# Last layer in units of 1024 tokens, stages without loops, and another order in a convolution block

## Chip, cores and metric

The kernel runs on one core of a Trainium2 chip. The metric is the device time of one execution in microseconds (us). Five engines run side by side and meet only at semaphores: TensorE (PE, matrix products into PSUM banks), VectorE (DVE), ScalarE (ACT), GpSimd (POOL) and SyncE (SP, which here issues all DMA transfers).

## The reference

The input is 16 images of 64 x 64 pixels with 96 channels. Layer 0 is a convolution block, layer 1 an attention in the frequency domain and a small network in low precision:

```python
x = x + _L0_conv_ref(_gn(x), ...)      # group norm, upsample x2, 96->384, polynomial, 384->96, low-pass, every 2nd pixel
t = _to_tokens(x)                      # (16, 4096, 96)
t = t + _L1_attn_ref(_ln_t(t), ...)    # norm, 96->192, relu, FFT over tokens, diagonal product, relu, inverse FFT, 192->96
t = t + _L1_ffn_ref(_ln_t(t), ...)

def _qlinear(x, W, b):                 # in _L1_ffn_ref; q_mul: 5 exponent, 2 mantissa bits, q_acc: 5 and 10
    y = q_acc(jnp.einsum('bsk,nk->bsn', q_mul(x), q_mul(W)))
    return q_acc(y + q_mul(b))
h = jax.nn.relu(_qlinear(x, W1, b1))   # 96 -> 384
y = _qlinear(h, W2, b2)                # 384 -> 96
```

## The kernel before

Four stages run one after the other, with a barrier between them. Images are taken in 8 pairs. Each stage has its own queues written out by hand: for every engine a function `step` or `image` lists what it does in one step, and semaphores tie them. In the middle of a stage this list stands in a hardware loop (`Fori`): all that the loop's body contains is in memory once, and the engine branches back after each iteration. The first and the last step or image stand outside as straight code.

*Convolution* (`conv_layer`, names with c_). An image is 24 blocks. PE's list for block i (in `image` of the tensor queue) is: widening of block i (L481, L482, L486, nine products that use all 128 columns of PE), narrowing of block i-1 (L500, 36 products; each uses 64 of PE's columns), upsampling, and at most one "fill". Upsampling has two parts: `columns_up` in even blocks (L469, for block i+2; products of 64 rows of PE) and `rows_up` in odd blocks of a pair's second image (L459, for the next pair; 64 rows too). A fill is work for the way down: `columns_down` (L513, 64 columns of PE) or `rows_down` (L524, 64 columns), which a table spreads over the blocks:

```python
DOWN_AT = {12 + x: x for x in range(ND - 2)} | {NB - 1: ND - 2, NB + 1: ND - 1}   # ND = 12, NB = 24
ROWS_AT = {6 + f: f for f in range(NR)}                                            # NR = 6
```

So fills stand in blocks 6 to 21 and 23, and in block 1 of the next image; the first image has no rows_down. In turn ACT normalises what upsampling gives (L623) and forms the linear part (L631), POOL splits the normalised values into a high and a low part (L397, L399), and DVE multiplies (L730) and empties narrowing and fills. The loop here runs over three double pairs on every engine.

*Row stage* (`attention_rows`, r_): 128 steps of 512 tokens: normalise, transpose, project, Fourier transform along rows. PE, ACT, DVE and SP have a loop of three iterations of 32 steps, POOL one of four. *Column stage* (`attention_columns`, m_): Fourier transform along columns, product, inverse; a loop of three iterations of 30 steps, the last 30 steps are straight code.

*Last layer* (`finish`, f_). A unit n is 1024 tokens; it is worked on in two steps i = 2n and 2n+1 of 512 tokens. There are 64 units, 16 in an iteration. Per unit: PE returns the rows from the frequency domain and adds the residual (`back`, L1768), ACT copies this out (`keep_back`, L1842), DVE takes statistics (L1901) and moments of the layer norm, POOL the root (L1724), DVE normalises (L1932). Then for each step: PE transposes (L1779), ACT copies the tokens as 8-bit floats (L1849), PE widens into three banks (L1790), ACT copies to 16-bit (L1855), DVE adds the bias and clips (L1940), DVE casts two thirds of the hidden layer and ACT one third to 8-bit floats (L1951, L1862), PE narrows (L1803), ACT copies (L1868), DVE adds the bias (L1959), POOL adds the result to the residual (L1731), SP stores. ACT's third of the cast stands in the same step as the copy whose bias it needs, and DVE's final bias one step later.

## Time and profile before

| | |
|---|---|
| median of 3 runs | 3379.52 us (3374.97 to 3385.45) |
| profiled execution | 3385.56 us, span 3383.2 us, 111889 instructions |
| busy | PE 3072.7 (91%), DVE 2165.4 (64%), ACT 1987.7 (59%), POOL 1236.0 (37%) |

The page's 40 slices of 84.6 us each show the stages:

```profile
PE   6999999999999999999999879997899998777776
PEld 5888888888888888888888746664788887333333
DVE  3645646546546546456455457775777776899998
ACT  3555555545555545555555335564667675688887
POOL 4524424324334334344233245553000000455565
PEclk9999999999999999999999979998999999899999
DMA  2434544454355265255434577665866662967652
```

Each digit is a tenth of the slice in which the engine was busy. The convolution fills the first 22 to 23 slices, then come the row stage, from slice 28 on the column stage (POOL has nothing there) and from slice 34 on the last layer. A busy share is an average, and an engine with a full share may still hold small gaps; what sets the pace has to be read from each stage. In the chain of waits, followed back from the last instruction, the lines are:

```profile
DVE f_xh L1932 3%; DVE f_st L1901 2%; DVE f_z L1940 2%; DVE f_h L1951 2%; DVE f_z L1959 1%; PE f_po L1768 0%; ACT f_y L1855 0%; DVE f_apart L1910 0%; DVE f_within L1919 0%; DVE f_between L1917 0%; DMA f_b2f<-in_L_ffn_b 0%; PE f_pm L1790 0%; POOL f_tn L1731 0%; DVE f_total L1909 0%; PE f_pt L1779 0%
```

### The profile page before, as it was taken

The page shows a single profiled execution, that of the slowest core. Times are in us where ns is not written, and L with a number is a line of the kernel's source. Part 1 is how long each engine was busy: PE and PEld are TensorE (multiplying, and loading weights), DVE is VectorE, ACT ScalarE, POOL GpSimd, SP SyncE. Part 2 cuts the span into 40 slices and gives each one's busy share as a digit, 9 for nine tenths or more (in the row PEclk, how much of TensorE's full clock was granted, in tenths as well). Part 3 has the DMA queues.
Part 4 walks back from the last instruction along what each step waited for, and adds up shares of the span by engine and source line. Part 5 has one row for each costly group of instructions (what it writes and reads, how often), then busy time and mean ns, then how long its engine had stood idle before and what let it go on. Part 6 is the DMA issues. An engine that isn't in the chain of part 4 may idle for free. (4 is left out here: it accounts for less than half of the span.)

```text
span 3383.2 us, 111889 instructions
## 1 busy us (share of the span) xinstructions
PE 3072.7 (91%) x41592; PEld 2433.3 (72%) x41592; DVE 2165.4 (64%) x6071; ACT 1987.7 (59%) x3233; POOL 1236.0 (37%) x1789
## 2 busy tenths in 40 slices
PE   6999999999999999999999879997899998777776
PEld 5888888888888888888888746664788887333333
DVE  3645646546546546456455457775777776899998
ACT  3555555545555545555555335564667675688887
POOL 4524424324334334344233245553000000455565
PEclk9999999999999999999999979998999999899999
DMA  2434544454355265255434577665866662967652
GB/s 86 70 58 96 83 76 95 66 82 101 55 98 102 45 107 88 52 103 83 70 55 73 88 252 203 199 196 140 191 151 161 156 159 86 247 148 162 154 125 60
DMA packets 369614, 391.05 MB, mean 116 GB/s; under 512 B 193606, under 2 KB 333994, under 8 KB 368810
## 3 DMA queue, kind: packets, MB, share of 16 engines
q1 hardware_dynamic: 369066, 383.77, 52.9%
q8 instruction: 341, 5.59, 0.7%
q14 instruction: 207, 1.70, 0.2%
HBM read 220.09 MB, written 163.58 MB: 113 GB/s over the span
## 5 line engine op out<-in xcount | busy, mean ns | idle before, releaser
L631 ACT ACTIVATE c_lin<-c_ph,c_coef 128x384 f32<-128x384 f32 x1152 | 720.1, 670 | 614.4 <-PE c_ph L486 611.0
L730 DVE TENSOR_TENSOR c_s<-c_lin,c_ph 128x384 f32<-128x384 f32 x1152 | 638.3, 554 | 523.0 <-ACT c_lin L631 516.8
L500 PE MATMUL c_pv<-c_w,c_s 128*64 128x96 f32 x13824 | 657.3, 249 | 0.0
L500 PEld LDWEIGHTS c_pv<-c_w,c_s 128*64 128x64 f32 x13824 | 585.1, 137 | 96.2 <-issue 96.0
L397 POOL CAST c_x_hi<-c_xn 96x384 fp32r<-96x384 f32 x384 | 193.2, 503 | 1116.0 <-ACT c_xn L623 1112.2
L481 PE MATMUL c_ph<-c_x_hi,c_w_hi 97*128 97x384 f32 x1152 | 429.9, 373 | 9.8 <-issue 8.3
L623 ACT ACTIVATE c_xn<-c_px,c_shift,c_rstd 96x384 f32<-96x384 f32 x384 | 254.5, 663 | 271.4 <-PE c_px L469 269.9
L399 POOL TENSOR_TENSOR c_x_lo<-c_xn,c_x_hi 96x384 fp32r<-96x384 f32 x384 | 386.8, 1007 | 30.8
L486 PE MATMUL c_ph<-c_x_lo,c_w_hi 97*128 97x384 f32 x1152 | 390.9, 339 | 0.8 <-issue 0.7
L482 PE MATMUL c_ph<-c_x_hi,c_w_lo 97*128 97x384 f32 x1152 | 388.4, 337 | 0.0
L481 PEld LDWEIGHTS c_ph<-c_x_hi,c_w_hi 97*128 97x128 f32 x1152 | 217.3, 189 | 145.9 <-issue 121.1
L1731 POOL TENSOR_TENSOR f_tn<-f_tn,f_z 128x384 f32<-128x384 f32 x128 | 165.4, 1292 | 206.7 <-DVE f_z L1959 206.7
L1333 PE MATMUL m_px<-fwd,m_a 128*128 128x128 f32 x1584 | 204.9, 281 | 37.2 <-DVE m_rb L1488 26.0
L750 DVE COPY c_u<-c_pe 128x384 f32<-128x384 f32 x192 | 107.1, 558 | 198.4 <-PE c_pe L513 189.2
L513 PE MATMUL c_pe<-c_v,c_down_w 128*64 128x192 f32 x2304 | 226.5, 331 | 3.3 <-issue 2.2
L1333 PEld LDWEIGHTS m_px<-fwd,m_a 128*128 128x128 f32 x1584 | 193.8, 195 | 43.7 <-issue 39.0
L482 PEld LDWEIGHTS c_ph<-c_x_hi,c_w_lo 97*128 97x128 f32 x1152 | 218.5, 190 | 0.0
L486 PEld LDWEIGHTS c_ph<-c_x_lo,c_w_hi 97*128 97x128 f32 x1152 | 217.7, 189 | 0.6 <-POOL c_x_lo L399 0.6
L739 DVE TENSOR_TENSOR c_v<-c_pv,c_const_v 128x288 f32<-128x288 f32 x384 | 173.7, 452 | 41.6 <-PE c_pv L500 41.6
L1713 POOL MEMSET f_power<- 128x8 f32 x1 | 0.1, 110 | 536.7 <-POOLq L1192 536.7
L997 PE MATMUL r_ph<-r_w,r_tt 97*128 97x192 f32 x1024 | 192.4, 332 | 0.0
L1855 ACT ACTIVATE f_y<-f_pm 128x1536 f16<-128x1536 f32 x128 | 184.6, 1442 | 9.6 <-PE f_pm L1790 9.6
(143 smaller groups left out, 5297.2 us busy)
## 6 DMA issues: line engine op xcount, KB each, us to landing
rows<-r_seg SPq DMA_DIRECT2D x256, 192.0 KB, 2.9
zt<-c_u SPq DMA_DIRECT2D x384, 96.0 KB, 2.3
c_z<-zt SPq DMA_DIRECT2D x96, 384.0 KB, 7.1
m_a<-rows SPq DMA_DIRECT2D x96, 288.0 KB, 5.3
c_xl<-in_x SPq DMA_DIRECT2D x32, 768.0 KB, 5.0
c_res<-in_x SPq DMA_DIRECT2D x96, 256.0 KB, 4.2
t<-c_res SPq DMA_DIRECT2D x96, 256.0 KB, 3.1
r_t<-t SPq DMA_DIRECT2D x32, 768.0 KB, 4.8
```

The lines of the kernel that those rows point to most:

```text
L397: nc.gpsimd.tensor_copy(x_hi[0:C, i % XS, :], xn[0:C, i % 2, :]).then_inc(hi_ready, 1)
L399: nc.gpsimd.tensor_tensor(x_lo[0:C, i % XS, :], xn[0:C, i % 2, :], x_hi[0:C, i % XS, :].bitcast(F32), ALU.subtract).then_inc(lo_ready, 1)
L481: nc.tensor.matmul(out, w1_hi[:, chunk], x_hi[:, i % XS, :], start=True, stop=False)
L482: nc.tensor.matmul(out, w1_lo[:, chunk], x_hi[:, i % XS, :], start=False, stop=False)
L486: nc.tensor.matmul(out, w1_hi[:, chunk], x_lo[:, i % XS, :], start=False, stop=True).then_inc(h_full, 1)
L500: last = nc.tensor.matmul(pv[SIDE * half:SIDE * (half + 1), i % 2, C * j:C * (j + 1)], s[:, i % 2, m, at:at + SIDE], w2[:, m, :], start=(m ...
L513: last = nc.tensor.matmul(pe_[SIDE * (r % 2):SIDE * (r % 2 + 1), to:to + 2 * C], down_w[:, n, :], v[:, at:at + 2, j, :], start=(j == GRID ...
L623: nc.scalar.activation(xn[0:C, i % 2, :], px[0:C, i % 2, 0:BN], ACT.Identity, bias=shift[:, par, b:b + 1], scale=rstd[:, par, b:b + 1]).th ...
L631: nc.scalar.activation(lin[:, m, :], ph[:, m, 0:BN], ACT.Identity, bias=coef[:, m, 1:2], scale=coef[:, m, 2:3]).then_inc(lin_ready, 1)
L730: nc.vector.tensor_tensor(s[:, i % 2, m, :], lin[:, m, :], ph[:, m, 0:BN], ALU.mult).then_inc(h_free, 1)
L997: last = nc.tensor.matmul(ph[:, i % 2, j // 2, at:at + CH], tt[:, i % 2, 128 * j:128 * (j + 1)], w1[:, :], start=True, stop=True)
L1333: last = nc.tensor.matmul(px[:, c % 2, bank, col:col + 128], a[:, slot(at), 128 * u:128 * (u + 1)], fwd[:, at, :], start=True, stop=True)
```

## The change

There are three parts. In a convolution block PE's list has the upsampling last, behind the fill. POOL's list of the convolution stage, and all lists of the row and the column stage, are written out without loops. In the last layer every list goes by units of 1024 tokens: the bias, cast, tokens, final bias, residual and roots are one instruction (or three) over twice the size, the moments are formed for two units at once, and the queues run further ahead: returns 8 units ahead, statistics 7, normalisation 3, the final bias 2 units behind. ACT's third of the cast stands a step behind, beside the next unit's copy. The bias works in place. This stage keeps its loop.

```diff
@@ conv_layer, tensor queue, image
                     elif not first:
                         narrow(base - 1, NB - 1, False)
-                    if i % 2 == 0 and (i + 2 < NB or b == 0 or more):
-                        pe.wait_ge(up_free, base + i + 2)
...
-                            columns_up(b, par, i // 2 + 1)
...
-                        rows_up(i // 2, px)
                     if b and more and i in GN_AT:
...
                             rows_down(n + ago, x)
                         last = fill
+                    if i % 2 == 0 and (i + 2 < NB or b == 0 or more):
+                        pe.wait_ge(up_free, base + i + 2)
...
+                            columns_up(b, par, i // 2 + 1)
...
+                        rows_up(i // 2, px)
@@ conv_layer, gpsimd queue
-            all_images(pool, image)
+            all_images(pool, image, False)
@@ attention_rows, tensor queue (likewise act, dve, sp; pool over PAIRS // U; attention_columns on every engine)
-            with pe.Fori(0, PAIRS // U - 1) as q:
+            for q in range(PAIRS // U - 1):
                 for i in range(1, NS + 1):
                     step(q, i, True)
@@ finish
-    NS = 2 * UNITS
+    TWO = UNITS // 2
+    BACK, NORM = 8, 3
-        y1 = sb("y1", [128, 2, HM, TOK], F16)
-        z1 = sb("z1", [128, 2, HM, TOK], F16)
+        y1 = sb("y1", [128, 2, HM, 2, TOK], F16)
@@ finish, gpsimd queue
+            def step(q, n, more):
+                if n > 1:
+                    residual(q, n - 2)
+                if n % 2 and there(n + 5, more):
+                    root(q, (n + 5) // 2)
@@ finish, tensor queue
+            def widen(q, n, b):
+                pe.wait_ge(t_free, UNITS * q + n + 2)
+                pe.wait_ge(m_free, 2 * (UNITS * q + n) + b + 1)
+                pe.sem_inc(begun, 1)
                 for m in range(HM):
-                    last = nc.tensor.matmul(pm[:, m, :], w1[:, 128 * m:128 * (m + 1)], xq[:, i % 2, :],
+                    last = nc.tensor.matmul(pm[:, m, :], w1[:, 128 * m:128 * (m + 1)], xq[:, n % 2, b, :],
                                             start=True, stop=True)
...
+            def step(q, n, more):
+                if there(n, more):
+                    widen(q, n, 1)
+                if there(n + 2, more):
+                    transpose(q, n + 2)
...
+                if there(n + BACK, more):
+                    back(q, n + BACK)
@@ finish, scalar queue
+            def step(q, n, more):
+                if there(n, more):
+                    accumulate1(q, n, 0)
+                if n > 1 and there(n - 2, more):
+                    accumulate2(q, n - 2, 1)
+                if there(n + 1, more):
+                    keep_tokens(q, n + 1)
+                if n and there(n - 1, more):
+                    last_chunk(q, n - 1)
+                if there(n, more):
+                    accumulate1(q, n, 1)
+                if n and there(n - 1, more):
+                    accumulate2(q, n - 1, 0)
+                if there(n + BACK - 1, more):
+                    keep_back(q, n + BACK - 1)
@@ finish, vector queue
-                    ins = nc.vector.tensor_scalar(z1[:, i % 2, m, :], y1[:, i % 2, m, :], b1q[:, m:m + 1], 0.0,
-                                                  ALU.add, ALU.max)
+                    last = nc.vector.tensor_scalar(y1[:, n % 2, m, :, :], y1[:, n % 2, m, :, :], b1q[:, m:m + 1], 0.0,
+                                                   ALU.add, ALU.max)
...
+            def step(q, n, more):
+                ready = n % 2 and there(n + 5, more)
+                if there(n, more):
+                    bias1(q, n)
+                if there(n + NORM, more):
+                    for b in range(2):
+                        normalise(q, n + NORM, b)
+                if n > 1 and there(n - 2, more):
+                    bias2(q, n - 2)
+                if there(n, more):
+                    quantise(q, n)
+                for stage in range(LN_STEPS):
+                    if ready:
+                        moments(q, (n + 5) // 2, stage)
+                    if stage < 2 and there(n + BACK - 1, more):
+                        stats(q, n + BACK - 1, stage)
```

`there(n, more)` is true for units that exist. PE's order in a convolution block that has both parts, before, from its narrowing (first row) to the next widening; c_px is written by upsampling, c_pe by a fill:

```order
L500 MATMUL c_pv<-c_w2,c_s 64x96 x18
L469 MATMUL c_px<-c_up,c_y1b 96x96 x8
L524 MATMUL c_pe<-c_z,c_down_h 64x512 x2
L481 MATMUL c_ph<-c_x_hi,c_w1_hi 128x384
L482 MATMUL c_ph<-c_x_hi,c_w1_lo 128x384
```

and the same place now:

```order
L508 MATMUL c_pv<-c_w2,c_s 64x96 x18
L532 MATMUL c_pe<-c_z,c_down_h 64x512 x2
L477 MATMUL c_px<-c_up,c_y1b 96x96 x8
L489 MATMUL c_ph<-c_x_hi,c_w1_hi 128x384
L490 MATMUL c_ph<-c_x_hi,c_w1_lo 128x384
```

Fill and upsampling have changed places; nothing else has. DVE's order in the loop of the last layer before, one unit from the statistics of its first half (f_xh normalised, f_z with the bias, f_h cast):

```order
L1901 BN_STATS f_st<-f_tn 128x6 x4
L1940 TENSOR_SCALAR f_z<-f_y,f_b1q 128x512 x3
L1932 TENSOR_SCALAR f_xh<-f_tn,f_mean,f_rstd 128x96 x4
L1959 TENSOR_TENSOR f_z<-f_y,f_b2q 128x384
L1951 CAST f_h<-f_z 128x1024
L1901 BN_STATS f_st<-f_tn 128x6 x4
L1909 TENSOR_TENSOR f_total<-f_st 128x8
L1940 TENSOR_SCALAR f_z<-f_y,f_b1q 128x512
L1917 SCALAR_TENSOR_TENSOR f_between<-f_apart 128x8
L1940 TENSOR_SCALAR f_z<-f_y,f_b1q 128x512
L1940 TENSOR_SCALAR f_z<-f_y,f_b1q 128x512
L1932 TENSOR_SCALAR f_xh<-f_tn,f_mean,f_rstd 128x96 x4
```

and now, one unit without moments and the beginning of one with them:

```order
L1980 TENSOR_SCALAR f_y<-f_y,f_b1q 128x1024 x3
L1969 TENSOR_SCALAR f_xh<-f_tn,f_mean,f_rstd 128x96 x8
L2000 TENSOR_TENSOR f_z<-f_y,f_b2q 128x768
L1991 CAST f_h<-f_y 128x2048
L1935 BN_STATS f_st<-f_tn 128x6 x8
L1980 TENSOR_SCALAR f_y<-f_y,f_b1q 128x1024 x3
L1969 TENSOR_SCALAR f_xh<-f_tn,f_mean,f_rstd 128x96 x8
L2000 TENSOR_TENSOR f_z<-f_y,f_b2q 128x768
L1991 CAST f_h<-f_y 128x2048
L1943 TENSOR_TENSOR f_total<-f_st 128x16
```

The moments have left the bias and stand between the statistics, once in two units. PE's order in the same loop, from one widening of a second half to the next (f_pm widening, f_pt transposes, f_pn narrowing, f_po return):

```order
L1809 MATMUL f_pm<-f_xq,f_w 128x512 x3
L1798 MATMUL f_pt<-f_ident,f_xh 96x128 x4
L1798 MATMUL f_pt<-f_ident,f_xh 96x128 x4
L1822 MATMUL f_pn<-f_w,f_h 128x96 x12
L1809 MATMUL f_pm<-f_xq,f_w 128x512 x3
L1822 MATMUL f_pn<-f_w,f_h 128x96 x12
L1785 MATMUL f_po<-f_cols,f_row_back 64x384 x4
L1785 MATMUL f_po<-f_t,f_ident 64x384 x4
```

The return stands between a widening and the next; before it stood between transposes and narrowing.

## Rows read from the trace of the kernel before

**Rows 1.** Busy us of each engine in two stretches; then TensorE clock, DMA share, GB/s.
```profile
200.00:1900.00 1700.00, 1688.49 (x25855) 1417.87 (x25856) 931.73 (x1897) 894.79 (x1518) 649.58 (x822) 1.00 0.46 81
2920.00:3015.00 95.00, 70.46 (x702) 36.24 (x702) 94.31 (x431) 84.29 (x119) 55.65 (x40) 1.00 0.86 198
```

**Rows 2.** Timeline (start, us, engine, line, operation): PE, first product of five blocks.
```profile
1255.40 0.45 PE L481 MATMUL c_ph<-c_x_hi,c_w_hi 97*128 97x384 f32 x1
...
1259.68 0.44 PE L481 MATMUL c_ph<-c_x_hi,c_w_hi 97*128 97x384 f32 x1
...
1263.09 0.45 PE L481 MATMUL c_ph<-c_x_hi,c_w_hi 97*128 97x384 f32 x1
...
1268.37 0.44 PE L481 MATMUL c_ph<-c_x_hi,c_w_hi 97*128 97x384 f32 x1
...
1272.63 0.45 PE L481 MATMUL c_ph<-c_x_hi,c_w_hi 97*128 97x384 f32 x1
```

**Rows 3.** Timeline, ACT in the row stage: second, third and 127th copy of projections.
```profile
1985.84 0.81 ACT L1051 ACTIVATE r_h<-r_ph 128x768 f32<-128x768 f32 x1 [0.71 <-PE r_ph L997]
...
1988.52 0.81 ACT L1051 ACTIVATE r_h<-r_ph 128x768 f32<-128x768 f32 x1 [0.47 <-PE r_ph L997]
...
2340.75 0.81 ACT L1051 ACTIVATE r_h<-r_ph 128x768 f32<-128x768 f32 x1 [0.48 <-PE r_ph L997]
```

**Rows 4.** Timeline, ACT in the column stage: the same step of three successive iterations.
```profile
2531.84 0.67 ACT L1415 ACTIVATE m_e<-m_px,m_ib,m_i 128x384 f32<-128x384 f32 x1
...
2655.32 0.67 ACT L1415 ACTIVATE m_e<-m_px,m_ib,m_i 128x384 f32<-128x384 f32 x1
...
2773.93 0.67 ACT L1415 ACTIVATE m_e<-m_px,m_ib,m_i 128x384 f32<-128x384 f32 x1
```

**Rows 5.** Timeline, DVE in the last layer.
```profile
3214.15 0.72 DVE L1901 BATCH_NORM_STATS2 f_st<-f_tn 128x6 f32<-128x96 f32 x4
3214.80 0.87 DVE L1940 TENSOR_SCALAR f_z<-f_y,f_b1q 128x512 f16<-128x512 f16 x3
3215.59 1.04 DVE L1932 TENSOR_SCALAR f_xh<-f_tn,f_mean,f_rstd 128x96 f32<-128x96 f32 x4
3216.55 0.34 DVE L1959 TENSOR_TENSOR f_z<-f_y,f_b2q 128x384 f16<-128x384 f16 x1
3216.82 0.68 DVE L1951 CAST f_h<-f_z 128x1024 fp8e5<-128x1024 f16 x1
3217.42 0.72 DVE L1901 BATCH_NORM_STATS2 f_st<-f_tn 128x6 f32<-128x96 f32 x4
3218.18 0.17 DVE L1909 TENSOR_TENSOR f_total<-f_st 128x8 f32<-128x8 f32 x1
...
3219.59 1.04 DVE L1932 TENSOR_SCALAR f_xh<-f_tn,f_mean,f_rstd 128x96 f32<-128x96 f32 x4
```

**Rows 6.** Timeline, ACT in the last layer.
```profile
3216.32 0.79 ACT L1842 ACTIVATE f_tn<-f_po 128x768 f32<-128x768 f32 x1
3217.01 1.44 ACT L1855 ACTIVATE f_y<-f_pm 128x1536 f16<-128x1536 f32 x1
3218.35 0.59 ACT L1849 ACTIVATE f_xq<-f_pt 96x512 fp8e5<-96x512 f32 x1
3219.49 0.49 ACT L1868 ACTIVATE f_y<-f_pn 128x384 f16<-128x384 f32 x1 [0.56 <-PE f_pn L1803]
3219.88 0.62 ACT L1862 ACTIVATE f_h<-f_z 128x512 fp8e5<-128x512 f16 x1
3220.40 1.44 ACT L1855 ACTIVATE f_y<-f_pm 128x1536 f16<-128x1536 f32 x1
```

**Rows 7.** Timeline, start of the last layer: second and third return, first bias.
```profile
2885.70 1.56 PE L1768 MATMUL f_po<-f_cols,f_row_back 64*64 64x384 f32 x8 [1.08 <-ACT f_tn L1842]
...
2889.66 1.56 PE L1768 MATMUL f_po<-f_cols,f_row_back 64*64 64x384 f32 x8 [1.12 <-ACT f_tn L1842]
...
2900.62 0.35 DVE L1940 TENSOR_SCALAR f_z<-f_y,f_b1q 128x512 f16<-128x512 f16 x1 [4.97 <-ACT f_y L1855]
```

More of the change, by code:

```diff
@@ L243, in conv_layer, with all_images, pairs @@
         x_pair = x.rearrange("(p b) h w c -> p (b h) (w c)", b=2)
-        def all_images(engine, image):
+        def all_images(engine, image, looped=True):
             for b in range(2):
                 image(0, b, 0, b == 0, True)
-            with engine.Fori(0, PAIRS // 2 - 1) as q:
-                for j in range(2):
-                    for b in range(2):
-                        image(2 * q + 1 + j, b, (1 + j) % 2, False, True)
+            def pairs(p, par):
+                for b in range(2):
+                    image(p, b, par, False, True)
+            if looped:
+                with engine.Fori(0, PAIRS // 2 - 1) as q:
+                    for j in range(2):
+                        pairs(2 * q + 1 + j, (1 + j) % 2)
+            else:
+                for p in range(1, PAIRS - 1):
+                    pairs(p, p % 2)
             for b in range(2):
@@ L966, in moments @@
                 pool.sem_inc(begun, 1)
-            with pool.Fori(0, PAIRS // U) as q:
+            for q in range(PAIRS // U):
                 for n in range(UNITS):
@@ L1025, in _ @@
             step(0, 0, True)
-            with pe.Fori(0, PAIRS // U - 1) as q:
+            for q in range(PAIRS // U - 1):
                 for i in range(1, NS + 1):
@@ L1072, in _ @@
             step(0, 0, True)
-            with act.Fori(0, PAIRS // U - 1) as q:
+            for q in range(PAIRS // U - 1):
                 for i in range(1, NS + 1):
@@ L1145, in _ @@
             step(0, 0, True)
-            with dve.Fori(0, PAIRS // U - 1) as q:
+            for q in range(PAIRS // U - 1):
                 for i in range(1, NS + 1):
@@ L1289, in _ @@
                 load_next(0, G)
-            with sp.Fori(0, PAIRS // U - 1) as it:
+            for it in range(PAIRS // U - 1):
                 for G in range(2, GROUPS_ + 2):
@@ L1309, in everywhere @@
                 step(0, c, True, True)
-            with engine.Fori(0, PAIRS // U - 1) as it:
+            for it in range(PAIRS // U - 1):
                 for c in range(AHEAD, AHEAD + STEPS):
@@ L1652, in finish, with everywhere, body, there @@
         place = lambda n: ((2 * n // UNITS) % U, n // 2 % PARTS, n % 2)
+        def everywhere(step):
+            def body(engine):
+                for n in range(2):
+                    step(0, n, True)
+                with engine.Fori(0, PAIRS // U - 1) as q:
+                    for n in range(2, UNITS + 2):
+                        step(q, n, True)
+                for n in range(2, UNITS + 2):
+                    step(PAIRS // U - 1, n, False)
+            return body
+        def there(n, more):
+            return n >= 0 and (n < UNITS or more)
         block = ctx.enter_context(nc.Block())
@@ L1820, in _ @@
             transpose(0, 0)
-            step(0, 0, True)
-            with pe.Fori(0, PAIRS // U - 1) as q:
-                for i in range(1, NS + 1):
-                    step(q, i, True)
-            for i in range(1, NS):
-                step(PAIRS // U - 1, i, False)
-            narrow(PAIRS // U - 1, NS - 1)
+            for n in range(5, 7):
+                back(0, n)
+            widen(0, 0, 0)
+            transpose(0, 1)
+            back(0, 7)
+            everywhere(step)(pe)
         @block.scalar
@@ L1871, in step @@
-            def step(q, i, more):
-                accumulate1(q, i)
-                if i + 1 < NS or more:
-                    keep_tokens(q, i + 1)
-                if i:
-                    accumulate2(q, i - 1)
-                last_chunk(q, i)
-                if i % 2 and (i // 2 + 4 < UNITS or more):
-                    keep_back(q, i // 2 + 4)
-            for n in range(4):
+                nc.scalar.activation(xq[:, n % 2, :, :], pt[0:C, :, :], ACT.Copy, saturate=False).then_inc(t_free, 1)
@@ L1883, in _ @@
+            for n in range(5):
                 keep_back(0, n)
             keep_tokens(0, 0)
-            step(0, 0, True)
-            with act.Fori(0, PAIRS // U - 1) as q:
-                for i in range(1, NS + 1):
-                    step(q, i, True)
-            for i in range(1, NS):
-                step(PAIRS // U - 1, i, False)
-            accumulate2(PAIRS // U - 1, NS - 1)
+            for n in range(5, 7):
+                keep_back(0, n)
+            everywhere(step)(act)
         @block.vector
@@ L1900, in stats, with moments @@
                 for w_ in range(TR_W):
-                    last = nc.vector.bn_stats(st[:, n % 2, TR_W * b + w_, :, :], tn[:, u, part, j, b, C * w_:C * (w_ + 1)])
+                    one = STATS * (n % 2) + TR_W * b + w_
+                    last = nc.vector.bn_stats(st[:, n // 2 % 2, one, :, :], tn[:, u, part, j, b, C * w_:C * (w_ + 1)])
                 last.then_inc(stats_ready, 1)
-            def moments(q, n, k):
-                each = st[:, n % 2, :, :, :]
-                if k == 0:
-                    dve.wait_ge(stats_ready, 2 * (UNITS * q + n + 1))
+            def moments(q, k, stage):
+                each = st[:, k % 2, :, :, :]
+                if stage == 0:
+                    dve.wait_ge(stats_ready, 4 * (TWO * q + k + 1))
                     nc.vector.tensor_tensor(total[:, :], each[:, :, 0, 1], each[:, :, 1, 1], ALU.add)
@@ L1983, in _ @@
+            dve.sem_inc(z2_ready, 2)
             dve.wait_ge(loaded, 16 * len(PRE))
```

247 lines of the change are left out of this document (111 added, 136 removed).

## The prediction

> **What bounds the kernel now.** I read the 40 slices first: TensorE is full through more than half of the span, then three shorter stages follow. The busy time by stretch says who sets each pace. In the convolution PE is busy 1688.49 of 1700 us and DVE and ACT little more than half, so PE's issue order is the clock there. In the last layer DVE is busy 94.31 of 95 us, ACT 84.29, PE 70.46, POOL 55.65 [rows 1]. The chain of waits agrees: its share of named work is nearly all DVE lines of the last layer. Next I read the timeline of PE over five convolution blocks, for what one block costs with and without its extra parts [rows 2]. For the row and column stages I followed one instruction that comes once per step and looked for steps longer than the rest [rows 3, 4]. For the last layer I read one unit of DVE and of ACT, instruction by instruction, by start times: busy times overlap by some 0.08 us, so the distance between two starts is what an instruction costs [rows 5, 6].
>
> **Part 1, the order in a convolution block.** Blocks begin with the widening at 1255.40, 1259.68, 1263.09, 1268.37 and 1272.63. The block at 1255.40 has upsampling and no fill: 4.28 us. The next has neither: 3.41. The one at 1263.09 has both: 5.28. The last has a fill alone: 4.26 [rows 2]. If parts simply added up, a block with both would cost 4.28 + 4.26 - 3.41 = 5.13; it costs 0.15 more. The narrowing ahead of a fill uses the same halves of PE's columns as the fill does; upsampling uses halves of the rows, the widening the whole array. With upsampling between narrowing and fill there are three changes of shape in the block, with the fill first there are two; a block with one part alone has one or two. So one change is worth about 0.15, and the new order saves it in each block that has both. These are, by the fill table: even blocks 6 to 20, 8 per image, 128; and, on the second image of a pair that has a successor, blocks 1, 7, 9, ... 19 with the row part of upsampling, 8 x 7 = 56; less 3 even blocks of the first image, which has no row fills: 181. 181 x 0.15 = **27 us**. Bounds: nothing (the excess may belong to the pair, in whatever order) and 0.25 x 181 = 45; I take the middle value because it is what the rows show in one pair of additions.
>
> The Trainium skill, TensorEngine Tiling (Array Packing), section Key Properties, says that changing the tiling mode drains TensorE. By it each change has a price whoever stands on either side, which gives the whole 27; without it the excess might stay and the sum would be 0. The trace's 0.15 agrees, but it cannot separate which of the changes costs it.
>
> What the move delays: ACT's normalisation for block i+2 now waits until the end of block i. That is already so in the block at 1255.40, which ends with upsampling, and the block behind it is the shortest of all, 3.41 us; POOL's split and the widening of i+2 come one block later. I cost it at nothing; without that cover it would be up to the length of the fill, about 0.9 us per block. POOL without its loop in this stage: POOL idles most of the time in the convolution (649.58 busy of 1700), PE keeps its loop and its own pause, so 0; bounds 0 and 4 us.
>
> **Part 2, no loops in the row and column stages.** In the row stage one step is 2.68 us. From the second step (1985.84) to the 127th (2340.75) there are 125 steps, 335.0 us at that pace; the rows give 354.91 [rows 3]. So **19.9 us** go in pauses where an iteration ends. In the column stage, an iteration of 30 steps takes 123.48 us across a loop's end (2531.84 to 2655.32) and 118.61 across the last exit, where code runs straight on (2655.32 to 2773.93) [rows 4]. The stage has two such ends: 2 x 4.87 = **9.7 us**. Straight-line code is priced by the same rows: the last 30 steps of either stage are straight already and run at the unchanged pace, with the same number of instructions to bring in. What may be late next is DMA, mostly six or seven tenths busy in these slices; without the pauses it has 5% more to do per time. I take the full sum, 29.6; bounds 15 and 32.
>
> **Part 3, the last layer.** One unit before, two halves of 512 tokens, is 3214.15 to 3219.59 plus the normalisation, sum and cast of the second half: 5.44 + 0.96 + 0.27 + 0.60 = 7.27 us [rows 5]. After it:
> - normalisation, 8 instructions, 2 x 0.96 = 1.92; statistics, 8, 2 x 0.65 = 1.30: the same.
> - bias of the hidden layer: three of 1024 instead of six of 512. 512 elements cost 0.79 / 3 = 0.26. A normalisation instruction of 96 elements costs 0.24, so most of 0.26 looks fixed; bounds 0.28 and 0.53, I take 0.40 as the middle. 3 x 0.40 = 1.20, was 1.59.
> - final bias, one of 768: the seven small instructions of 8 elements take 1.41 - 3 x 0.27 = 0.60, so 0.08 is fixed in each; 0.54 - 0.08 = 0.46, was 0.54.
> - cast, one of 2048: 1.20 - 0.08 = 1.12, was 1.20.
> - the seven small ones once per two units, a little longer: 0.32, was 0.60. The 0.11 wait ahead of them (0.76 from the statistics' start to them, against 0.65) goes: the statistics they need are now a step old.
>
> Sum 6.32, and 0.08 for the new waits: 6.40. Bounds: 6.0 and 6.8. The Trainium skill, VectorE: DVE Perf Modes, section on the errata, prices an SBUF instruction at 58 cycles plus elements by the mode's factor; an estimate from it for a merged pair of bias instructions saves 0.06 us, not 0.13, and the unit would be 6.61. The rows differ from the page (0.26 measured, 0.19 by that formula), and where they differ I go by the rows.
>
> Is DVE still what all wait for? ACT per unit: two copies of the hidden layer 2 x 1.34, two of the output 2 x 0.39, the return 0.69, tokens at most 2 x 0.49 (0.59 busy less the overlap), the last chunk at most 2 x 0.52: 6.17 at most [rows 6]. PE is 70.46 / 95 x 7.27 = 5.4. I walked the waits once round: cast of n (4.7 us after its unit's start), narrowing, output copy, return, hidden copy of n+2, output copy, tokens, last chunk, second hidden copy, bias of n+2: some 11.8 us for two units of 12.8. So DVE leads, with 1 us to spare. POOL has half as many roots of double size and half as many additions of double size, inside its 59%. Two iterations' ends stay in this stage as they were.
>
> The start grows: the first bias is at 2900.62, behind four returns, the first of which come 3.96 us apart [rows 7]. Now it stands behind seven, with three roots and three normalisations: five returns until 2901, two at a quicker pace, transposes, widening and two copies give 2912, 11.6 later. From there 63 units at 0.87 less: 54.8 - 11.6 = 43.2. At the end the last seven units lack statistics and go by ACT, at about 5.9 (3 us better), the last unit drains more slowly through a POOL addition of double size (2 us worse). **44 us**, bounds 18 and 60.
>
> **Sum.** 27 + 29.6 + 44 = 101. The profiled execution took 3385.56 us (span 3383.2); minus 101 is 3285. It lies 6 us above the median of the runs, 3379.52, so in the medians' terms I say 3278.5.
>
> **Rivals.**
> - *The excess of 0.15 belongs to the pair, not the order.* For it: no row shows a fill ahead of upsampling. Against: each part alone adds up cleanly. 3305.
> - *Bias by elements.* Merged instructions cost as much as the pairs; a unit is 6.8. For it: at the cast's pace, 0.60 - 0.08 for 1024 elements, 512 are 0.26 already. Against: nothing would then be left for the fixed part, which every other instruction has. 63 x 0.4: 3303.
> - *The change does not remove the pauses*, since code that never repeats must be brought in too. Against: the straight last iterations. 3308.
> - *Slower: ACT and PE in turns.* There is one set of banks for the hidden layer. PE's queue holds the return of n+8 ahead of the second widening, and that return waits for ACT's last copy of the step. If ACT has to wait out half of PE's 5.4 us, its unit is 8.9: 63 x 1.63 = 103 lost, 12 at the start, less 57 from the other parts: 3437. It decides from 8.0 us per unit. Against: in my walk each widening ends before ACT is free.
>
> **How the numbers follow.** Forecast as worked out 0.54; order gives nothing 0.16; bias by elements 0.13; both of these (3330) 0.05; pauses stay 0.05; nothing of the net is left (within 0.3%) 0.02; slower 0.05. 0.3% is about what a measurement of this kernel tells from no change. The likeliest is 3278. The low end takes the short bias, where ACT at 6.17 becomes the pace (63 x 0.23 = 14): 3262. The high end takes one rival and part of another: 3318. Faster 0.93.
>
> **What would show it.** Right: blocks with both parts at 5.13 in the new profile, and those with one part at 4.26 to 4.28; row steps all 2.68 and no stretch of low PE inside rows and columns; the bias of 1024 near 0.40 apart, bias to bias 6.4, DVE without idle time. Wrong: DVE waiting for ACT's copies in the last layer, ACT's copies waiting for the widening, blocks with both still at 5.28, or steps of 5 us and more in the row stage.

## The result and the profile after

The changed kernel takes 3329.69 us in the median of 4 runs (3322.83 to 3333.02), the kernel before 3377.24 in the runs beside them (3368.42 to 3385.45). The ratio is 0.9857, 95% interval 0.9827 to 0.9887. It is faster by 47.5 us, where 101 were forecast: 3329.69 lies above the range's high end, 3318. The profiled executions stand further apart, 3383.2 against 3321.0 us of span, since the one before was the slowest of its runs and the one after the quickest of its own. So stages are compared in the profiles, and totals by the ratios.

The busy share of the vector engine in the page's 40 slices, after:

```profile
DVE  3645645545546546556455547775777776899997
```

It looks as before: DVE has 8 and 9 tenths or more in the last slices, and nothing of what went wrong is to be seen. Each stage has to be read by itself. The next rows give for one line per stage the shortest, median and longest duration (ns) and the first and last start. Before:

```profile
L524 PE MATMUL c_pe<-c_z,c_down_h x384: 590/594/1116, 191.8 to 1957.0; 96*64 96x512 f32 x192
...
L1051 ACT ACTIVATE r_h<-r_ph x128: 811/812/813, 1983.5 to 2343.1; 128x768 f32<-128x768 f32 x128
...
L1371 PE MATMUL m_pq<-m_g,back x528: 326/326/430, 2394.0 to 2864.7; 128*128 128x192 f32 x176
...
L1768 PE MATMUL f_po<-f_cols,f_row_back x512: 482/533/900, 2881.8 to 3341.4; 64*64 64x384 f32 x171
```

and after:

```profile
L532 PE MATMUL c_pe<-c_z,c_down_h x384: 590/594/1116, 189.8 to 1936.5; 96*64 96x512 f32 x192
...
L1059 ACT ACTIVATE r_h<-r_ph x128: 811/811/813, 1963.4 to 2303.3; 128x768 f32<-128x768 f32 x128
...
L1379 PE MATMUL m_pq<-m_g,back x528: 322/326/430, 2355.1 to 2813.6; 128*128 128x192 f32 x176
...
L1785 PE MATMUL f_po<-f_cols,f_row_back x512: 482/504/899, 2830.0 to 3254.1; 64*64 64x384 f32 x171
```

| stretch of the profile | before | after | change | forecast |
|---|---|---|---|---|
| to the convolution's last fill | 1957.0 | 1936.5 | -20.5 | -27 |
| row stage, first to last copy | 359.6 | 339.9 | -19.7 | -19.9 |
| end of the row stage to the last m_pq | 521.6 | 510.3 | -11.3 | -9.7 |
| last layer, first return to the end of the span | 501.4 | 491.0 | -10.4 | -44 |

In this pair of profiles three parts came nearly as worked out; the last layer fell short by 34 us of its 44. The rows add up to 62 us, 14 more than the medians differ by, so they tell better where time went than how much. The vector engine there, two units after the change (start, us, engine, line, operation; columns as in [rows 5]):

```profile
3210.13 1.37 DVE L1980 TENSOR_SCALAR f_y<-f_y,f_b1q 128x1024 f16<-128x1024 f16 x3
3211.42 2.00 DVE L1969 TENSOR_SCALAR f_xh<-f_tn,f_mean,f_rstd 128x96 f32<-128x96 f32 x8
3213.33 0.55 DVE L2000 TENSOR_TENSOR f_z<-f_y,f_b2q 128x768 f16<-128x768 f16 x1
3213.80 1.21 DVE L1991 CAST f_h<-f_y 128x2048 fp8e5<-128x2048 f16 x1
3214.94 1.66 DVE L1943 TENSOR_TENSOR f_total<-f_st 128x16 f32<-128x16 f32 x1
...
3218.31 1.27 DVE L1980 TENSOR_SCALAR f_y<-f_y,f_b1q 128x1024 f16<-128x1024 f16 x3
3219.50 2.00 DVE L1969 TENSOR_SCALAR f_xh<-f_tn,f_mean,f_rstd 128x96 f32<-128x96 f32 x8
...
3224.30 1.36 DVE L1980 TENSOR_SCALAR f_y<-f_y,f_b1q 128x1024 f16<-128x1024 f16 x3
```

and GpSimd over the same stretch (L1754 adds the result to the residual, L1747 is the root), where a bracket gives the idle time before:

```profile
3213.96 2.59 POOL L1754 TENSOR_TENSOR f_tn<-f_tn,f_z 128x768 f32<-128x768 f32 x1 [3.54 <-DVE f_z L2000]
3218.47 3.09 POOL L1747 TENSOR_TENSOR f_rstd<-f_var,f_power 128x16 f32<-128x16 f32 x1 [1.92 <-DVE f_var L1955]
3222.04 2.56 POOL L1754 TENSOR_TENSOR f_tn<-f_tn,f_z 128x768 f32<-128x768 f32 x1 [0.49 <-DVE f_z L2000]
```

Biases start 8.18 and 5.99 us apart in turn, 14.17 for two units, where 12.8 were forecast and 14.54 were taken before. In the long one stands f_total, an addition of 16 elements. With 8 elements it took 0.17 us before [rows 5]; here it takes 1.66. It ends at 3216.60, and GpSimd's residual addition ends at 3213.96 + 2.59 = 3216.55. Of the 32 additions f_total in the trace 27 are so long; beyond 0.17 they hold 40 us, and each ends 0.04 to 0.05 us behind an addition of GpSimd. This time is booked as *busy*: no wait, no idle time and no releaser is shown. Before, GpSimd's addition had half the size:

```profile
3216.97 1.30 POOL L1731 TENSOR_TENSOR f_tn<-f_tn,f_z 128x384 f32<-128x384 f32 x1 [0.30 <-DVE f_z L1959]
```

Four statistics (3217.42 to 3218.07) covered nearly all of it up to its end at 3218.27, and f_total came to its last 0.09 us.

### The profile page after: what moved, and what is told of

The parts are those of the page before. It is cut to its first block and busy times, and to the rows that moved or that the text cites. A ratio compares the mean times of both kernels' runs of the same rounds, so it can differ in the third digit from the quotient of the medians.

```text
span 3321.0 us, 108299 instructions
## 1 busy us (share of the span) xinstructions
PE 3041.6 (92%) x41592; PEld 2440.5 (73%) x41592; DVE 2141.0 (64%) x5527; ACT 1965.8 (59%) x3105; POOL 1221.3 (37%) x1693
## 5 line engine op out<-in xcount | busy, mean ns | idle before, releaser
L1754 POOL TENSOR_TENSOR f_tn<-f_tn,f_z 128x768 f32<-128x768 f32 x64 | 163.3, 2552 | 141.9 <-DVE f_z L2000 141.9
L1882 ACT ACTIVATE f_y<-f_pm 128x1536 f16<-128x1536 f32 x128 | 185.7, 1451 | 19.4 <-issue 12.2
L521 PEld LDWEIGHTS c_pe<-c_v,c_down_w 128*64 128x64 f32 x2304 | 153.8, 137 | 15.7 <-issue 1.3
```

Of the source, the lines that this page charges most:

```text
L521: last = nc.tensor.matmul(pe_[SIDE * (r % 2):SIDE * (r % 2 + 1), to:to + 2 * C], down_w[:, n, :], v[:, at:at + 2, j, :], start=(j == GRID ...
```

## The experiments

**Where f_total stands.** Theory 1: f_total is held until GpSimd's addition has ended. Theory 2: it is long by itself. Theory 3: a ring of engines sets the pace anyway.

```diff
@@ finish, vector queue, step: both statistics groups first
+                for b in range(2):
+                    if there(n + BACK - 1, more):
+                        stats(q, n + BACK - 1, b)
                 for stage in range(LN_STEPS):
                     if ready:
                         moments(q, (n + 5) // 2, stage)
-                    if stage < 2 and there(n + BACK - 1, more):
-                        stats(q, n + BACK - 1, stage)
```

> The changed kernel with one edit: in a vector step of the last layer both statistics groups of the unit are issued first and the three groups of moments after them, so that the two-input addition f_total stands about 2.4 us behind the cast's start instead of 1.1 us. All work is kept. Theory 1 (f_total, a vector instruction with two inputs in SBUF, is held until GpSimd's residual addition of 2.56 us has ended): its 1.66 us falls to about 0.3 to 0.4, the pair of units from 14.17 to about 12.9 us, the last layer by about 31 x 1.25 = 39 us; the time about 3290 us, ratio to the kernel before about 0.974. Theory 2 (f_total is long because it waits for its own engine's statistics or because 16 rows of two halves are slow to read, wherever it stands): it stays at 1.6 us, pair 14.2, ratio 0.985. Theory 3 (the ring of TensorE, ScalarE and VectorE sets the pace of 7.09 us and f_total only fills a gap): f_total gets short, but another vector instruction waits as long, pair 14.2, ratio 0.985.

Measured: ratio 0.9796 (0.9781 to 0.9811). The same pieces of DVE, then of POOL, in this run:

```profile
3200.33 1.22 DVE L1991 CAST f_h<-f_y 128x2048 fp8e5<-128x2048 f16 x1
3201.47 1.36 DVE L1935 BATCH_NORM_STATS2 f_st<-f_tn 128x6 f32<-128x96 f32 x8
3202.75 0.33 DVE L1943 TENSOR_TENSOR f_total<-f_st 128x16 f32<-128x16 f32 x1
...
3203.11 0.17 DVE L1945 TENSOR_TENSOR f_inner<-f_st 128x16 f32<-128x16 f32 x1
3203.43 0.17 DVE L1951 SCALAR_TENSOR_TENSOR f_between<-f_apart 128x16 f32<-128x16 f32 x1
...
3200.49 2.56 POOL L1754 TENSOR_TENSOR f_tn<-f_tn,f_z 128x768 f32<-128x768 f32 x1 [3.54 <-DVE f_z L2000]
```

f_total is 0.33 long and ends at 3203.08, GpSimd at 3203.05: theories 2 and 3 fall. But the pair is 13.52, not 12.9, and the ratio misses 0.974. The statistics that had stood between the groups of moments had covered the time from one group to the next; now f_between starts 0.32 us behind f_inner instead of 0.10, and later groups likewise. This order pays for part of what it frees.

Half way, with the first group of moments between the two statistics groups:

```diff
@@ finish, vector queue, step
+                if there(n + BACK - 1, more):
+                    stats(q, n + BACK - 1, 0)
+                if ready:
+                    moments(q, (n + 5) // 2, 0)
+                if there(n + BACK - 1, more):
+                    stats(q, n + BACK - 1, 1)
-                for stage in range(LN_STEPS):
+                for stage in range(1, LN_STEPS):
```

> The changed kernel with the first group of moments between the two statistics groups, so that f_total starts some 1.8 us behind the cast's start. All work is kept. Theory 1 (held until GpSimd's addition ends): f_total about 1.0 us, half way between the 1.66 us of the changed kernel and the 0.3 us expected with it after both; pair about 13.5 us, about 20 us off the changed kernel. Theory 2 (long by itself): 1.66 us and no gain. Theory 3 (the ring sets the pace): shorter f_total, pair still 14.2 us.

Measured in one run, DVE, then POOL:

```profile
3195.53 0.97 DVE L1943 TENSOR_TENSOR f_total<-f_st 128x16 f32<-128x16 f32 x1
...
3193.90 2.56 POOL L1754 TENSOR_TENSOR f_tn<-f_tn,f_z 128x768 f32<-128x768 f32 x1 [3.54 <-DVE f_z L2000]
```

f_total takes 0.97 us (3195.53 to 3196.50; GpSimd until 3196.46), the pair 13.93 us. The hold follows the place: 1.66, 0.97, 0.33. The pair falls by less than the hold does, for the reason above.

**How long GpSimd's addition is**, at an unchanged order. This kernel leaves out the second half of the final sum:

```diff
@@ finish, gpsimd queue, residual
-                at = tn[:, u, part, j, :, :].rearrange("p b (w c) -> p (b w) c", c=C)
-                nc.gpsimd.tensor_tensor(at, at, z2[:, n % 2, :, :], ALU.add)
+                at = tn[:, u, part, j, 0, :].rearrange("p (w c) -> p w c", c=C)
+                nc.gpsimd.tensor_tensor(at, at, z2[:, n % 2, 0:TR_W, :], ALU.add)
```

> The changed kernel, order untouched, in which GpSimd's residual addition covers only the first half of each unit's tokens (the second half of the final sum is left out), so that it takes about 1.3 us instead of 2.56. Theory 1: f_total, which starts about 1.0 us behind the start of that addition, is held for about 0.3 us (0.3 to 0.45 long instead of 1.66), pair about 12.9 us. Theory 2: f_total stays 1.66 us, pair 14.2. Theory 3: f_total short, pair 14.2 us.

Measured in one run: pair 13.34 us. In one unit:

```profile
3197.52 1.86 POOL L1754 TENSOR_TENSOR f_tn<-f_tn,f_z 128x384 f32<-128x384 f32 x1 [4.16 <-DVE f_z L2000]
...
3198.50 0.93 DVE L1943 TENSOR_TENSOR f_total<-f_st 128x16 f32<-128x16 f32 x1
```

f_total ends at 3199.43, GpSimd's addition at 3199.38. The end agrees again; the sizes do not: the addition took 1.86 us, not the 1.29 of the same form before, f_total 0.93 instead of the 0.3 to 0.45 expected, and the pair missed 12.9. In many other units f_total or even f_apart slipped through in 0.17 and the next one was held:

```profile
3210.70 1.21 DVE L1991 CAST f_h<-f_y 128x2048 fp8e5<-128x2048 f16 x1
3211.84 0.17 DVE L1943 TENSOR_TENSOR f_total<-f_st 128x16 f32<-128x16 f32 x1
3211.93 0.92 DVE L1944 TENSOR_TENSOR f_apart<-f_st 128x16 f32<-128x16 f32 x1
```

That looks like turns: the cast holds GpSimd off, and the first to come when it ends holds off the other. It also says that the span of GpSimd's addition includes waiting. The last additions of the traces bear this out: with no vector work beside them they take 1.64 us (768 elements, after) and 0.91 (384, before).

**Cast against GpSimd.** A version with the moments ahead of f_z (below), and in it the cast ahead of f_z too:

```diff
@@ finish, vector queue, step
+                if there(n, more):
+                    quantise(q, n)
                 if n > 1 and there(n - 2, more):
                     bias2(q, n - 2)
-                if there(n, more):
-                    quantise(q, n)
```

> The version with the moments ahead of f_z, and in it the cast ahead of f_z, so that GpSimd's residual addition no longer starts beside a cast but beside the statistics. All work is kept. In the changed kernel the addition takes 2.56 us beside a cast that has some 0.98 us to go, 1.64 us at the very end with no vector work beside it; in the run with half the elements 1.86 and 0.91. Theory X (cast and GpSimd's addition exclude each other too: the addition's span holds the rest of the cast): the addition takes 1.64 us in nearly all units. Theory Y (the addition takes 2.56 us by itself and only its last one is short for some other reason): 2.56 us. The pair of units stays at 12.8 us in both, since the vector engine sets the pace.

Measured in one run, POOL grouped by line and form from 2900 to 3280:

```profile
L1754 POOL TENSOR_TENSOR f_tn<-f_tn,f_z 128x768 f32<-128x768 f32 x57 | 93.5, 1640 | 178.2 <-DVE f_z L2000 178.2
```

Theory X holds: 1.64 us in the mean over 57. So 2.56 is 0.92 of waiting for the cast and 1.64 of addition, the 1.29 of before is 0.38 + 0.91, and the 1.86 is 0.95 + 0.91. The pair was expected at 12.8 and came out at 13.24: the bias now meets the addition's end and costs 1.51 us start to start instead of 1.29. That was missed by both theories, and it agrees with the hold. The 1.29 holds a little of it too: the first of the three bias instructions takes 0.57 where an addition ends 0.29 us behind its start and 0.47 elsewhere in the changed kernel, 0.79 in this version. Three free ones cost 1.19.

**Which instructions are held.** First one small instruction with a single input ahead of f_total:

```diff
@@ finish, vector queue, moments
                     dve.wait_ge(stats_ready, 4 * (TWO * q + k + 1))
+                    nc.vector.tensor_scalar(within[:, :], each[:, :, 0, 1], 0.5, None, ALU.mult)
```

> The changed kernel with one small vector instruction added directly ahead of f_total: 128x16 with a single input from the same statistics buffer (its result is not used). All work is kept. Theory 1 in its narrow form (only a second SBUF input is held by GpSimd's addition): the added instruction takes 0.15 to 0.2 us at the place where f_total stood for 1.66, and f_total behind it takes about 1.57 us and still ends with GpSimd's addition; pair 14.18 us as before. Theory 1 in a wide form (any small instruction behind the cast, or the first to read the statistics, is held): the added one takes about 1.6 us and f_total behind it 0.17.

Measured in one run:

```profile
3211.91 1.63 DVE L1943 TENSOR_SCALAR f_within<-f_st 128x16 f32<-128x16 f32 x1
```

f_total behind it took 0.17, and the pair 14.24. So the narrow form, by which only a second input is held, falls. The next kernel separated the wide form from a hold by kind of instruction:

```diff
@@ finish, vector queue, moments, ahead of everything else
+                if stage == 0 and k % 8 == 1:
+                    nc.vector.tensor_scalar(spare[:, 16:32], power[:, :], 0.5, None, ALU.mult)
...
+                if stage == 0 and k % 8 == 4:
+                    nc.vector.bn_stats(spare[:, 64:70], power[:, :])
```

> The changed kernel with one small vector instruction ahead of f_total that reads a constant 128x16 float buffer and waits for nothing; its form changes from pair of units to pair (result not used, all work kept). Forms: one input times a constant; times a value per partition; a two-input addition; batch-norm statistics of 16 elements; a copy; subtract and multiply by values per partition; one input with every second element. The run with the added one-input instruction showed that a second SBUF input is not needed: it was held for 1.63 us. Theory 1b (held is every form that the engine speeds up by reading over the pair it shares with GpSimd, or that has two inputs): the constant, copy, two-input and both per-partition forms take 1.4 to 1.65 us and f_total behind them 0.17; the statistics form takes about 0.15 and f_total behind it 1.5; the every-second-element form is open. Theory 1c (what is held is the first instruction that reads the statistics buffer or carries its wait): all added ones 0.1 to 0.2 us, f_total 1.5 us.

Measured in one run, the added instruction for two of the forms, addition and statistics, and f_total behind each:

```profile
2985.50 1.62 DVE L1947 TENSOR_TENSOR f_spare<-f_power 128x16 f32<-128x16 f32 x1
2987.05 0.17 DVE L1958 TENSOR_TENSOR f_total<-f_st 128x16 f32<-128x16 f32 x1
...
3004.01 0.17 DVE L1949 BATCH_NORM_STATS2 f_spare<-f_power 128x6 f32<-128x16 f32 x1
3004.09 1.53 DVE L1958 TENSOR_TENSOR f_total<-f_st 128x16 f32<-128x16 f32 x1
```

Every form but the statistics was held, for 1.60 to 1.66 us: one input times a constant, times a value per partition, with two values per partition, the addition, the copy, and the one with every second element. The statistics took 0.17 in all four of their places, and f_total behind them 1.53. In the first three places, where GpSimd has no addition yet, the forms that are held elsewhere took 0.16 to 0.22. So the hold is neither f_total's own nor that of two inputs; theory 1b has it right. The Trainium skill, SBUF — State Buffer, section SBUF: two separate sides, says that VectorE and GpSimd share one pair of ports under an exclusive lock, which a vector instruction needs in a two-port mode or with two SBUF inputs and which whoever starts first keeps for the whole instruction. The holds of 0.33 to 1.66 us, those of the cast over GpSimd, and the free statistics agree with it. One thing in the traces does not: GpSimd's root (L1747) also reads and writes SBUF, and it holds nothing. In the changed kernel 230 normalising instructions, each with two values per partition, a kind that was held above, ran wholly inside a root; they took 0.319 us in the mean, as did the 280 with no GpSimd work beside them. Here the measurement decides: what holds is the addition. The root itself seems to be kept waiting at times. It takes 2.91 us with no vector work beside it, 3.09 where it ends 0.06 us behind a normalisation, and 4.22 in the version with the cast first, where it ends 0.05 us behind that cast; with the late moments it took 2.91 beside a normalisation too. What it waits for, and why it does not hold in turn, is open.

**The moments where GpSimd rests**, around the normalisation and ahead of f_z:

```diff
@@ finish, vector queue, step
-                if there(n + NORM, more):
-                    for b in range(2):
-                        normalise(q, n + NORM, b)
+                for stage in range(LN_STEPS):
+                    if ready:
+                        moments(q, (n + 5) // 2, stage)
+                    if stage < 2 and there(n + NORM, more):
+                        normalise(q, n + NORM, stage)
...
-                for stage in range(LN_STEPS):
-                    if ready:
-                        moments(q, (n + 5) // 2, stage)
-                    if stage < 2 and there(n + BACK - 1, more):
-                        stats(q, n + BACK - 1, stage)
+                for b in range(2):
+                    if there(n + BACK - 1, more):
+                        stats(q, n + BACK - 1, b)
```

> The changed kernel with one edit: in a vector step of the last layer the three groups of moments stand around the two normalising groups, ahead of the addition f_z which releases GpSimd's residual addition, and both statistics groups stand after the cast. All work is kept. No vector instruction with two inputs in SBUF then stands beside GpSimd's addition. Theory 1 (such an instruction is held until GpSimd's ends, and that alone took the gain): f_total 0.17 us, pair of units 12.7 to 12.8 us instead of 14.18, first to last bias about 412 us instead of 450, about minus 38 us: 3290 us, ratio 0.974. Theory 3 (behind the stall stands a ring of ScalarE and TensorE that is hardly shorter): f_total 0.17, but the pair stops at 13.3 us or more with the vector engine idle in between, at most minus 24 us, ratio 0.978 or more.

Measured: ratio 0.9724 (0.9709 to 0.9739), 3295.31 us, where 3290 was expected. DVE:

```profile
3194.44 1.37 DVE L1980 TENSOR_SCALAR f_y<-f_y,f_b1q 128x1024 f16<-128x1024 f16 x3
3195.73 0.17 DVE L1943 TENSOR_TENSOR f_total<-f_st 128x16 f32<-128x16 f32 x1
...
3201.14 1.37 DVE L1980 TENSOR_SCALAR f_y<-f_y,f_b1q 128x1024 f16<-128x1024 f16 x3
...
3207.24 1.36 DVE L1980 TENSOR_SCALAR f_y<-f_y,f_b1q 128x1024 f16<-128x1024 f16 x3
```

6.70 and 6.10 us, 12.80 for the pair, as two of the forecast's units of 6.40. Part of that is luck: the forecast had 0.16 in it for new waits, which did not come, and the first bias of both units is held for 0.10 instead. None of the 32 f_total is longer than 0.25. From first to last bias it is 414.0 us instead of 450.4. Against the changed kernel the ratio is 0.9724 / 0.9857 = 0.9865, some 45 us, with an uncertainty of about 11 as the two come from different comparisons; the profiles show 36 from first to last bias.

**The other parts alone**, in the kernel before. The order in the convolution (the lines are those of the change's first part):

```diff
@@ conv_layer, tensor queue, image
-                    if i % 2 == 0 and (i + 2 < NB or b == 0 or more):
...
                             rows_down(n + ago, x)
                         last = fill
+                    if i % 2 == 0 and (i + 2 < NB or b == 0 or more):
```

> The kernel before with one edit: in a convolution block on TensorE the upsampling work stands last instead of between filling and downsampling. The changed kernel's convolution ended 20.5 us earlier and its blocks with two parts were 0.14 to 0.16 us shorter each. Theory A (each of about 160 to 180 blocks saves one change of TensorE's tile shape): minus 20 to minus 25 us, about 3355 against 3377, ratio 0.993 to 0.994, blocks 5.25 and 5.13 us. Theory B (the gain in the changed kernel came from something else in its program, such as the shorter loops of the later stages): nothing, ratio 1.000, blocks 5.39 and 5.28 us.

Ratio 0.9932 (0.9911 to 0.9953), some 23 us. Blocks of TensorE with both parts are 5.25 and 5.13 us, as in the changed kernel: theory A. This run shows that the order does it. That a change of shape is what costs the 0.15 is a reading that fits; no run separates it.

The loops of the row and column stages:

```diff
@@ attention_rows and attention_columns, every engine
-            with pe.Fori(0, PAIRS // U - 1) as q:
+            for q in range(PAIRS // U - 1):
```

> The kernel before with one edit: the loops of the row and column stages written out on all engines. Theory A (each back edge costs the refill of an engine's instructions, 1.6 to 9 us in the traces): the row stage about 20 us shorter (359.6 to 340) and the column stage about 10 us shorter, together minus 30 us, ratio 0.991, as these stages went in the changed kernel. Theory B (written out, the program streams its instructions and other steps get longer, or the later stages pay): less than 15 us, ratio above 0.995.

Ratio 0.9937 (0.9923 to 0.9951), some 21 us, a third under the 30 expected. The row stage is 342.0 us instead of 359.6. First m_e to last m_pq takes 480.3 instead of 488.4. That is 25.7 in one profile. There the last layer, whose code is the same in both, gives 4.9 back: 506.3 us from its first return to the end instead of 501.4. Its two distances between biases at the loop's ends are 13.4 and 15.8 us, before 11.1 and 11.6. Why they grew is open.

The changed last layer in the kernel before:

```diff
@@ program: finish as in the changed kernel, conv_layer, attention_rows and attention_columns as before
-    NS = 2 * UNITS
+    TWO = UNITS // 2
+    BACK, NORM = 8, 3
```

> The kernel before with the last layer of the changed kernel alone (units of 1024 tokens, final sum beside cast and statistics); convolution, row and column stage as before. In the two profiles the last layer went from 501.4 to 491.0 us, and the order in the convolution and the written-out loops alone gave ratios of 0.9932 and 0.9937. Theory A (the parts add up, and what is left of 0.9857 is the last layer's): minus 3 to minus 10 us, ratio 0.997 to 0.999. Theory B (the last layer gives more and the parts overlap): minus 15 us or more, ratio below 0.9955.

Ratio 0.9977 (0.9963 to 0.9991), 8 us, with the same 27 held f_total. The parts add up: 0.9932 x 0.9937 x 0.9977 = 0.9847, and 0.9857 was measured for all together.

**What the remaining loops cost.** On the version with the moments ahead, the last layer's loop written out, then the convolution's too:

```diff
@@ finish, every engine
-                with engine.Fori(0, PAIRS // U - 1) as q:
+                for q in range(PAIRS // U - 1):
@@ all_images (second kernel only)
-        def all_images(engine, image, looped=True):
+        def all_images(engine, image, looped=False):
```

> As the version with the moments ahead of f_z, and the loop of the last layer written out too on every engine. In the changed kernel the two back edges of this loop each lengthened one distance between two biases by 4 to 6 us. Theory A (instruction refill): both go, minus 9 to minus 11 us, ratio 0.003 below the looped version. Theory B (the excess is the change of token segments, which a written-out program has too): no gain, same ratio.

Ratio 0.9689 (0.9673 to 0.9705), 3281.88 us: theory A, with 12 us by the ratios and 13 by the medians where 9 to 11 were expected. The looped version has two distances of 10.01 and 12.20 between biases; here all but the first four and the last five are 6.1 or 6.7, and first to last bias takes 401.4 us instead of 414.0.

> As the version before, with the convolution's loop over images written out too, so that no loop is left. In the kernel before, TensorE stood idle 3.99 and 4.33 us at the two back edges of this loop and its clock was lower behind them. Theory A: both go, minus 8 to minus 14 us, ratio 0.003 to 0.004 below. Theory B (a program several times as long streams its instructions worse): the same or slower.

Ratio 0.9641 (0.9624 to 0.9657), 3269.08 us: the best version, 3.6% below the kernel before, where the changed kernel is 1.4% below. Theory A again, with 16 us by the ratios and 13 by the medians where 8 to 14 were expected. TensorE's two pauses at this loop's ends, 4.71 and 4.76 us in the version before it, are gone.

## Why the prediction was wrong

- *Part 1, one change of shape 0.15 us.* Right, and a little too large. Blocks with `columns_up` and a `rows_down` fill went from 5.28 to 5.13 as said, those with `columns_up` and `columns_down` from 5.39 to 5.25, and those with `rows_up` from 5.72 to 5.57 and from 5.84 to 5.71. The convolution gained 20.5 in the profiles and 23 alone, of 27. The 181 blocks together gave 23.3. Some was given back: the blocks with the group-norm sums, 14 in all, became 0.09 and 0.14 longer (1.6 us), and the 75 with `columns_down` alone 0.02 (1.7 us). The prediction had not looked at these.
- *Part 2, pauses at the loops' ends.* Rows: 19.9 said, 19.7 measured in the profile; 2.68 from step to step with two exceptions of 2.84 and 2.98, where "all 2.68" was said. Columns: 9.7 said, 11.3 measured with the way into the stage. The run alone gave 21, inside the bounds of 15 to 32; what the last layer gave back there was in no term.
- *Part 3.* This failed, in one term. "The seven small ones once per two units, a little longer: 0.32" puts 0.64 into a pair. The unit that has them is 2.19 longer than the other (8.18 against 5.99). Of this 1.49 is f_total's hold beside GpSimd's addition, 0.10 the hold of a bias, and 0.60 are the seven themselves. So their own cost was right, and the wait for the other engine was put at nothing. The pair without f_total's hold is 14.17 - 1.49 = 12.68; the version that avoids it has 12.80, as the bias is held in both of its units. Every other duration was right: bias 1.19 to 1.29 for three (1.20 said), f_z 0.47 (0.46), cast 1.14 (1.12), and DVE was the bound, without idle time, as said.
- *Why it was missed.* The prediction took f_total's 0.17 from [rows 5] and moved the instruction to another neighbour. It looked for waits in semaphores and queues, as if the engines met only there, and said of POOL only that its doubled work fits "inside its 59%". GpSimd did have the time to spare; what counted was which vector instruction stood beside its addition. A hint was the pair of starts, f_total at 3218.18 and GpSimd's addition from 3216.97: f_total stood at its tail. No row before showed a hold, though, so the price could not be read from it. With the change the statistics no longer stand between cast and f_total, and the addition is twice as long.
- *Start and tail.* The first bias came 25.7 us behind the stage's first return, 18.8 before: 6.9 later where 11.6 was said. After the last bias 14.9 us are left, 13.45 before: 1.5 longer, 2 said. The last distances are 5.6 to 7.4 us, where about 5.9 was said.
- *Rivals.* The bias by elements fell (0.40 each), the order gave its gain alone, the pauses went, the slower case did not come. The forecast's loss was none of the four; the range's high end of 3318 took "one rival and part of another" and had no room for a wait that no row had shown.
- *The sum.* 27 + 29.6 + 44 = 101. By parts alone 23 + 21 + 8 = 52, together 47.5. Of the missing 49 by parts, 36 are the last layer's, 9 those of the loops, 4 the convolution's. With the moments moved (0.9724) the whole change gives some 93 of the 101.

## What to carry to other kernels

When an instruction of VectorE is moved or GpSimd's work doubled, lay the two engines' timelines side by side and see which vector instructions other than statistics stand beside an addition of GpSimd. Here they took turns, whole instruction by whole instruction, and a hold was shown as busy time of an instruction far too long for its size. GpSimd's roots did not hold anyone, so the kind of its instruction matters too. Compare one line's duration before and after by its form, before looking for waits. A small dependent group belongs where GpSimd rests and between other work that covers its latency; both are needed, as the order with late moments showed.

## What the runs showed of the hardware

- A vector instruction of 16 elements was held up to 1.66 us by GpSimd's addition, and a GpSimd addition of 1.64 us took 2.56 beside a vector cast. Statistics instructions ran at full speed beside it. A GpSimd root of 3.09 us held no vector instruction (0.319 us for a normalising one inside it and away from it).
- Spans of GpSimd can therefore hold waiting: 0.91 and 1.64 us of work for 384 and 768 elements were recorded as 1.29 and 2.56.
- Writing out the two remaining loops was worth 0.35% and 0.48% (12 and 16 us by the ratios, 13 and 13 by the medians): the back edges of the last layer had made two distances of 6 us into 10.0 and 12.2.
